# Four up-projection blocks of a mixture of experts computed as three rounded products each

### Which function is being tuned?

```python
raw_gates = softmax(einsum('bnd,de->bne', x, w_gating))      # 16 experts, top 2, limited capacity
...                                                          # -> dispatch, combine
expert_in = einsum('bnd,bnec->ebcd', x, dispatch)
hidden = relu(einsum('ebcd,edh->ebch', expert_in, w1))       # w1: 16 x 512 x 64
expert_out = einsum('ebch,ehd->ebcd', hidden, w2)            # w2: 16 x 64 x 512
y = einsum('ebcd,bnec->bnd', expert_out, combine)
```

### Which lines change?

The blocks 4 to 7 of the up-projection become three rounded products per chunk. ScalarE copies the high parts of the second half of the weights after qT, and those of xT after the exponentials of the gates; GpSimd subtracts for the low parts, of the weights ahead of its first work on the mix, of xT ahead of the selectors. The gate spread waits for spread alone, and pick keeps its own semaphore.

```diff
@@ gpsimd
             nc.gpsimd.memset(hx[:, :, :, HD:HD + 1], 1.0).then_inc(consts, 1)
+            w = Weight("up0")
+            for c in range(C):
+                pool.wait_ge(up0_high, c + 1)
+                nc.gpsimd.tensor_tensor(w.low(c)[:, D:], w.at(c, D), high[2 * c + 1].bitcast(f32), ALU.subtract)\
+                    .then_inc(up0_low, 1)
...
             roots(2)
+            def xT_low_part(t, i, n):
+                cols = slice(t * P, (t + 1) * P)
+                pool.wait_ge(xT_ready[t], i + 1)
+                pool.wait_ge(xT_high, n)
+                nc.gpsimd.tensor_tensor(xT_lo[:, :, cols], xT[:, :, cols], xT_hi[:, :, cols].bitcast(f32),
+                                        ALU.subtract).then_inc(xT_low, 1)
+            for t in range(T):
+                xT_low_part(t, 1, t + 1)
             pool.wait_ge(masks_ready, 1)
             then(nc.gpsimd.memset(spread[:, :, :, :].bitcast(f32), 0.0))
-            for p in (0, LOW):
-                fill(spread[p:p + EXPERTS[0], :, :, :], 0, [[-2, 8], [-1, 2], [0, FF]], 1)
+            fill(spread[0:EXPERTS[0], :, :, :], 0, [[-2, 8], [-1, 2], [0, FF]], 1)
+            low = spread[LOW:LOW + EXPERTS[0], :, :, :]
+            nc.gpsimd.affine_select(out=low, in_=low.bitcast(f32), compare_op=ALU.not_equal,
+                                    fill=1.0, base=0, pattern=[[-2, 8], [-1, 2], [0, FF]], channel_multiplier=1)\
+                .then_inc(spread_ready, 1)
+            pool.wait_ge(spread_ready, 1)
...
@@ scalar
+            w = Weight("up0")
+            for c in range(C):
+                act.wait_ge(*arrived(w.unit(c)))
+                copy(high[2 * c + 1], w.at(c, D)).then_inc(up0_high, 1)
             yT_part(0, (4, 5))
...
             gate_exp(0)
+            def xT_high_part(t, i):
+                act.wait_ge(xT_ready[t], i + 1)
+                copy(xT_hi[:, :, t * P:(t + 1) * P], xT[:, :, t * P:(t + 1) * P]).then_inc(xT_high, 1)
+            for t in range(T):
+                xT_high_part(t, 1)
...
@@ tensor
+            def up_split(m0, m1):
+                w = Weight("up0")
+                pe.wait_ge(xT_low, T)
+                for m in range(m0, m1):
+                    dst, o = half(m // 2, m % 2), (m - C) * P
+                    for c in range(C):
+                        pe.wait_ge(up0_low, c + 1)
+                        mm(dst, high[2 * c + 1][:, o:o + P], xT_hi[:, c, :], start=c == 0, stop=False)
+                        mm(dst, high[2 * c + 1][:, o:o + P], xT_lo[:, c, :], start=False, stop=False)
+                        ins = mm(dst, w.low(c)[:, D + o:D + o + P], xT_hi[:, c, :], start=False, stop=c == C - 1)
+                    if m % 2:
+                        ins.then_inc(up_full, 1)
...
             up("up0", 0, 4)
             positions(0, 7)
-            up("up0", 4, 6)
+            up_split(4, 6)
             gate_rows(0, 6)
-            up("up0", 6, 7)
-            pe.wait_ge(selectors_ready, 1)
+            up_split(6, 7)
+            pe.wait_ge(spread_ready, 1)
             gate_spread(0, (4, 5, 7, 6))
-            up("up0", 7, 8)
+            up_split(7, 8)
             down("down0", 0, bank[0][:, :], 8, 0, False)
...
+            pe.wait_ge(selectors_ready, 1)
             for j in range(2):
                 broadcast(PAIR[j], 2 * j, alT, src_full)
```

More of the change, by code:

```diff
@@ L252, in gps_two_layers @@
         xT_high, xT_low = sem("xT_high"), sem("xT_low")
+        up0_high, up0_low, spread_ready = sem("up0_high"), sem("up0_low"), sem("spread_ready")
         dve_step, pool_step = sem("dve_step"), sem("pool_step")
@@ L364, in _ @@
                 .then_inc(selectors_ready, 1)
+            pool.wait_ge(selectors_ready, 1)
             roots(3)
@@ L535, in _ @@
             xT_part(2, 4)
[L538 to L542, removed]
+            xT_high_part(0, 2)
             hx_part(0)
-            xT_high_part(1)
+            xT_high_part(1, 2)
             act.wait_ge(wa_full, 2)
@@ L1039, in xT_low_part @@
                 dve.wait_ge(xT_ready[t], 3)
-                dve.wait_ge(xT_high, t + 1)
+                dve.wait_ge(xT_high, T + t + 1)
                 V.tensor_tensor(xT_lo[:, :, cols], xT[:, :, cols], xT_hi[:, :, cols].bitcast(f32), ALU.subtract)\
@@ L1414, in rows_split @@
                 cols = slice(t * P, (t + 1) * P)
-                pe.wait_ge(xT_low, t + 1)
+                pe.wait_ge(xT_low, T + t + 1)
                 for c in chunks:
```

### What does the profiler show before the change?

The page is one execution under the profiler, slowest core; times in us unless marked ns, Lnnn a source line. Parts: engine busy times, 40 slices in busy tenths (PEclk is TensorE's granted clock), DMA queues, the critical chain, the costliest instruction groups (busy, mean ns, idle before and its releaser), DMA issues.

```text
span 199.6 us, 2731 instructions
## 1 busy us (share of the span) xinstructions
PE 192.8 (97%) x902; PEld 129.6 (65%) x902; DVE 141.4 (71%) x432; ACT 69.5 (35%) x164; POOL 35.3 (18%) x48
## 2 busy tenths in 40 slices
PE   6999999999999999999999999999989999999993
PEld 4787464776653689864457667889873464588741
DVE  3799889999868462179553878999964778946312
ACT  2356564521511211153112059970445112114400
POOL 5400020000034119700117038000300011110000
PEclk9999999999999999999999999999999999999999
DMA  6999899992506320039000000000029100000002
GB/s 185 329 401 376 184 388 419 410 406 70 181 0 212 119 94 0 0 90 328 2 0 3 0 2 0 3 0 0 0 61 322 41 0 0 2 3 0 0 0 105
DMA packets 8956, 23.64 MB, mean 118 GB/s; under 512 B 2408, under 2 KB 2408, under 8 KB 8944
## 3 DMA queue, kind: packets, MB, share of 16 engines
q1 hardware_dynamic: 8656, 23.42, 33.1%
q10 hardware_dynamic: 288, 0.07, 0.2%
HBM read 22.95 MB, written 0.52 MB: 118 GB/s over the span
## 4 chain that ended last, share of the span: by engine, by line
PE 91%; DVE 5%; issue 1%; POOL 1%; ACT 0%; POOLq 0%; DVEq 0%
PE bank L1277 15%; PE bank L1303 12%; PE bank L1394 11%; PE bank L1406 8%; PE bank L1314 7%; PE bank L1352 7%; PE bank L1449 5%; PE bank L1464 3%; PE bank L1358 3%; PE bank L1418 3%; PE bank L1291 2%; PE bank L1420 2%; PE bank L1419 2%; PE bank L1528 2%; PE bank L1343 2%; DVE raw_r L732 1%
## 5 line engine op out<-in xcount | busy, mean ns | idle before, releaser
L1303 PE MATMUL bank<-raw,xT 128*128 128x512 f32 x56 | 25.0, 594 | 0.0
L1394 PE MATMUL bank<-xT,raw 128*128 128x256 f32 x96 | 22.6, 385 | 0.0
L1406 PE MATMUL bank<-raw,ring 128*128 128x512 f32 x48 | 21.3, 592 | 0.0
L332 POOL TENSOR_TENSOR rstd<-veps,minus_half 128x1 f32<-128x1 f32 x12 | 7.9, 658 | 70.1 <-DVE veps L642 47.5
L1394 PEld LDWEIGHTS bank<-xT,raw 128*128 128x128 f32 x96 | 17.6, 190 | 2.4
L878 DVE TENSOR_SCALAR ring<-iota_bf,edges,radix 128x128 bf16<-128x128 bf16 x64 | 17.5, 312 | 0.1
L1303 PEld LDWEIGHTS bank<-raw,xT 128*128 128x128 f32 x56 | 10.2, 190 | 11.2 <-issue 11.0
L1406 PEld LDWEIGHTS bank<-raw,ring 128*128 128x128 f32 x48 | 9.0, 190 | 9.7 <-issue 9.6
L1314 PE MATMUL bank<-xT,raw 128*128 128x256 f32 x64 | 15.0, 385 | 0.2 <-issue 0.2
L1352 PE MATMUL bank<-raw,yT 128*128 128x512 f32 x32 | 14.5, 594 | 0.0
L456 ACT ACTIVATE ring<-iota_bf,turn 128x256 bf16<-128x256 bf16 x32 | 13.2, 499 | 2.7 <-PE bank L1464 2.7
(11 more groups left out here) (281 smaller groups left out, 360.9 us busy)
## 6 DMA issues: line engine op xcount, KB each, us to landing
raw<-in_up SPq DMA_DIRECT2D x6, 512.0 KB, 8.9
raw<-in_down SPq DMA_DIRECT2D x6, 512.0 KB, 13.1
raw<-in_k SPq DMA_DIRECT2D x4, 512.0 KB, 5.8
raw<-in_q SPq DMA_DIRECT2D x4, 512.0 KB, 6.5
raw<-in_v SPq DMA_DIRECT2D x4, 512.0 KB, 7.4
raw<-in_out SPq DMA_DIRECT2D x4, 512.0 KB, 5.7
raw<-in_gat SPq DMA_DIRECT2D x4, 512.0 KB, 9.8
raw<-in_gnn SPq DMA_DIRECT2D x2, 512.0 KB, 10.8
```

The source lines that it names most:

```text
L1303: ins = mm(bank[banks[t]][:, :], xT_at(c, t), w.at(c), start=c == 0, stop=c == C - 1)
L1394: ins = mm(half(m // 2, m % 2), w.at(c, m * P, (m + 1) * P), xT_at(c), start=c == 0, stop=c == C - 1)
L1406: ins = mm(dst, hid[:, m, cols], w.at(m), start=m == 0 and not opened, stop=m == k - 1)
```

### What were the times without the change?

| | before |
|---|---|
| time, median of 3 (lowest to highest) | 203.5 us (203.04 to 203.54) |
| profiled execution: its time / its span | 201.59 us / 199.6 us |
| PE busy, instructions | 192.8 us (97%), 902 |
| DVE busy | 141.4 us (71%) |
| ACT busy | 69.5 us (35%) |
| POOL busy | 35.3 us (18%) |
| chain that ended last | PE 91%, DVE 5%, issue 1%, POOL 1% |

### Did it help?

Run time went up by 1.7%.

The changed kernel takes 205.88 us (median; 205.41 to 206.92) against 203.47 us for the kernel before, measured beside it: ratio 1.0169, 95% interval 1.0112 to 1.0225. It is slower by 2.4 us; the prediction had it faster by 1.3 us.

What follows compares the result with a forecast made beforehand. TensorE was taken to set the pace, with the selector wait as other limit. Shorter blocks (1.3 us) plus early signal (0.3) less switching (0.3) gave net -1.3 us: 202.2 us, range 201.4 to 203.1.

Steps and rivals of the forecast that it cites:

- both engines wait there for others, and the parts are ready before TensorE asks: GpSimd's subtractions and ScalarE's copies near 44 to 49 and 71 to 75 us were claimed to cost no time.
- strongest way to a slower kernel: Subtractions hold up VectorE at 44 to 49 us: 2.5 us lost against 1.3 gained, 204.7 us; slower at all: 0.06.
- The gain: Between positions and transposed gates: 1.3 us from rounded products, about 0.3 from the early signal, less 0.3 for switching.
- The selectors and the second pair of parts: Before the gate spread, dropping the selector wait gives about 0.3 us; xT's parts near 71 to 75 us are ready in time.
- The granted clock is full in every slice: Where the change acts, TensorE was taken to run at full clock throughout; no cost was set for a lower clock.

### Why was the prediction wrong: the added subtractions were not off the path?

**Main cause: four subtractions on GpSimd hold up VectorE, and TensorE waits for VectorE.** They make the low parts of the weights, and fell at 43.5 to 48.9 us, where VectorE builds the adjacency matrices that TensorE's next products need. A VectorE instruction that takes 0.43 us took 1.32 us and a pair of 0.49 us took 2.54 us; TensorE started the products with these matrices (the walk) 2.83 us late. With only ScalarE's copies and these subtractions put into the kernel before, and all its products of the up-projection left float32, the same delay appeared and the kernel took 207.72 us against 201.93; more than the delay, since the clock was lower too (0.975 to 0.992) and VectorE was held up once more, beside GpSimd's selectors. With the subtractions moved to VectorE, and everything else of the change kept, the delay vanished and the kernel took 201.94 us against 201.93.

**The step that failed** was "both engines wait there for others, and the parts are ready before TensorE asks". GpSimd was idle and the parts were in time; but an idle engine is not a free one if its work blocks a busy neighbour. The prediction named this as its strongest way to a slower kernel and priced it at 2.5 us (2.8 us measured, 2.9 us inside the instructions), but gave all ways to a slower kernel together a chance of 0.06, and no row that it showed spoke against this one.

Which instructions are held up can be read off the trace. Held: the TENSOR_SCALAR from SBUF to SBUF, and the TENSOR_TENSOR with two SBUF inputs. Not held, at 0.68 us before and after: the two between them that take one input from a PSUM bank. Each held instruction ended 0.15 to 0.3 us after a subtraction of GpSimd had ended, though it had started 1.0 to 1.2 us before that end. The Trainium skill (SBUF — State Buffer, "Who interferes with whom") states just this: VectorE with two SBUF inputs contends with a GpSimd instruction that reads SBUF, VectorE in a two-port mode (tensor_scalar can enter one) contends with any, "Whoever issues first gets the shared pair for the whole instruction", and an instruction with at most one SBUF input outside those modes does not contend. By that rule the forecast of the delay was to be had from the list of instructions at 44 to 49 us; the trace agrees in all four rows.

**The gain was right.** Sixteen groups of one float32 product turned into three rounded ones, and the wait for the selectors (the matrices that spread the gates) dropped: 1.3 us forecast; 1.31 us measured from the first rounded product to the first one of the down-projection. The three products follow each other after 0.12 us, as the walk's did. With the subtractions moved off GpSimd, the one execution at full clock took 199.96 us, against 201.25 to 202.01 us of the kernel before at full clock; the medians of all executions are equal.

**The selectors and the second pair of parts were rightly off the path.** The low parts of xT (the activations) on GpSimd held up two VectorE instructions of the routing masks (0.64 instead of 0.17 us, 1.21 instead of 0.19 us), but the masks were still there 3.3 us before TensorE's prefix sums asked for them (78.29 against 81.60 us).

**The clock was missing from the sum.** "The granted clock is full in every slice" was true of the one profiled execution of before. A stretch at 1.2 GHz cost 1.6 to 1.7 us where TensorE is busy (the first half of the up-projection: 8.68 against 6.99 us), and 0.95 us right behind the wait, where at full clock TensorE waits another 0.41 us for VectorE. Five of eight executions of the changed kernel had a mean clock of 0.983 and three 0.975. With TensorE's 2.1 us wait filled by idle products, whose results nothing uses, the kernel took 204.60 us with a clock of 0.992 in all four executions, on the chip where the changed kernel took 206.35 us. In one profile of the changed kernel the clock falls right behind the wait, from 50.3 to 53.7 us, and again at 74 us; in another it holds there and falls at 73.4 and 111 us. So a part of the loss, about 1.75 us, goes with the wait through the clock. It is an association seen on one chip with 4 executions each, with 10 more of the filled kernel on another; why the fall at 74 us, 23 us after the wait, goes with it stays open. Rounded products are not needed for that fall: with the copies and subtractions alone it came too, at the same place. But the wait is not the only thing either: with the subtractions on VectorE, and so without the wait, 9 of 10 executions had a mean clock below 1 (mostly 0.991), against 8 of 19 of the kernel before on that chip, so something else in the change seems to bring a stretch as well; what, is not shown.

The sum as the runs show it: -1.3 us for the blocks, +2.8 us for VectorE's delay, and about one stretch at half clock more than before, +1.7 us, is 3.2 us. In the two measurements of the changed kernel the medians differ by 2.4 us and by 3.3 us (206.35 against 203.03). Without the clock the sum is +1.5 us: the one execution at full clock with the wait filled took 203.59 us, 1.6 to 2.3 us more than the kernel before at full clock.

### What carries over to other kernels?

Before work is given to an idle GpSimd, list what VectorE does in those microseconds. Here a tensor_scalar from SBUF to SBUF grew from 0.43 to 1.32 us, and instructions with two SBUF inputs from 0.25 to about 1.3 us, beside GpSimd subtractions of 1.3 to 1.5 us; others from SBUF (the MAX8 and FIND_INDEX8 of the routing, 0.25 and 0.17 us) kept their length. Place such work where VectorE is idle, or reads PSUM, or has slack before TensorE. When the busy time of an engine grows while its instruction count stays the same, look for a neighbour that blocks it; and read the granted clock of several executions before taking a profile's full clock for granted.

### What did the runs show of the hardware that was not expected?

- The hold is one for one: a pair of VectorE instructions of about 0.25 us each took 1.27 and 1.35 us, each ending 0.15 us after one GpSimd subtraction of about 1.28 us. GpSimd pays less: its first two subtractions took 1.44 and 1.46 us.
- GpSimd's selectors hold VectorE up as well, when they meet it: in the kernel before with the copies and subtractions alone, two instructions of 0.19 us took 1.39 and 1.87 us beside them, and TensorE waited 0.60 us for the gates.
- TensorE's clock fell to 1.2 GHz while its busy time read nearly full (3.83 of the 3.9 us from 69.0 to 72.9 us, then all of it; 3.24 of the 3.6 us ahead of the second fall, 107.3 to 110.9 us). In the first profile of the changed kernel TensorE made transposes and products of 16 columns up to 0.5 us before the first fall (69.3 to 72.9 us), and transposes and products of 2 columns up to 0.9 us before the second (107.8 to 110.1 us); between them and the fall stood products of 256 columns. In the kernel before the same work stands in the same places, and 14 of 26 executions had no such stretch.
- With 17 idle bf16 products of 256 columns in a 2.1 us wait the changed kernel was 1.75 us faster on one chip, although nothing needed their result.
